# Key projections of a graph-transformer layer: replicated by matrix products on TensorE, or written to device memory and read back twice

### Which function is being tuned?

```python
# x is the result of layers 0 to 2, (4096, 128); H, C = 4, 32
q = (x @ Wq + bq).reshape(n, H, C)
k = (x @ Wk + bk).reshape(n, H, C)
v = (x @ Wv + bv).reshape(n, H, C)
attn = einsum('nhc,mhc->hnm', q, k) / sqrt(C)      # masked where adj == 0, then softmax over m
out = einsum('hnm,mhc->hnc', alpha, v)             # then transposed to (n, C*H)
x_r = x @ Ws + bs
beta = sigmoid(concat([out, x_r, out - x_r]) @ Wb)
return layernorm(x + beta * x_r + (1 - beta) * out)
```

### Which lines change?

The products with `spread`, the constant itself and its load are gone, as is the copy `x3c` of x ahead of the transposes. VectorE and ScalarE write the high and low keys to `k_out` as before, and two transfers per block put them into a new tensor `k_dram` in device memory, twice the 128 x 4096 float32 values in all. After every second block four transfers, one per head, read 1024 columns of 64 rows of it into `keys`, each of the 64 rows twice (4 x 128 x 4096 float32 values in all). They are issued behind the stores of the odd block and wait until the keys of both blocks have landed. The scores of the first row block wait for the quarter of the keys that they read. Further: the queries are read with the high part and the low part each repeated, since the order of the key rows is now (high, low, high, low); x is saved in 16 transfers during layer 2 and not in one after it; the first two loads of adjacency rows for the mask are issued earlier, and the others behind the stores of a block; the first transpose and the first key product are placed inside the last round of layer 2; the order of the VectorE work of a block is key, value, skip, query.

```diff
@@ -143,6 +143,7 @@
         var_e = sb("var_e", [P, CT])
         rstd = sb("rstd", [P, CT])
         rest_dram = nc.dram_tensor("rest_dram", (2, HC, P, HW), F32, kind="Internal").ap()
+        k_dram = nc.dram_tensor("k_dram", (HEADS, 2 * C, N), F32, kind="Internal").ap()
         q_dram = nc.dram_tensor("q_dram", (2, HEADS * C, N), F32, kind="Internal").ap()
@@ -204,15 +205,14 @@
                  [xb[:, i * N // 2:(i + 1) * N // 2].bitcast(BF16) for i in range(HT)]]
         rows3 = [sb(f"rows3_{k}", [P, QW], F32, l3) for k in range(2)]
         qs = [sb(f"qs{h}", [P, HW], F32R, l3) for h in range(HEADS)]
+        early = ExitStack()
+        x3t = [sb(f"x3t{b}", [D, CW], F32, early) for b in range(2)]
+        early.close()
         score = [sb(f"score{b}", [P, N], F32, l3) for b in range(2)]
         prep = ExitStack()
-        x3t = [sb(f"x3t{b}", [D, CW], F32, prep) for b in range(2)]
         skip_out = [sb(f"skip_out{b}", [P, CW], F32, prep) for b in range(2)]
         q_out = [sb(f"q_out{b}", [P, 2, CW], F32R, prep) for b in range(2)]
-        x3c = [sb(f"x3c{b}", [P, CW], F32, prep) for b in range(2)]
         k_out = [sb(f"k_out{b}", [P, 2, CW], F32R, prep) for b in range(2)]
-        spread_f = sb("spread_f", [P, HEADS, 2, P], F32, prep)
-        spread = sb("spread", [P, HEADS, 2, P], F32R, prep)
         prep.close()
         probt = sb("probt", [P, NT, HW], F32, l3)
         rest_in = sb("rest_in", [P, 2, HW], F32, l3)
...
@@ -327,8 +326,8 @@
         CHAIN01 = (23, 17)
         FIN2 = 7
         FIN3 = 8
-        PPA, PPD = 4, 6
-        PPM = 8
+        PPA, PPD = 2, 4
+        PPM = 4
...
@@ -468,6 +467,10 @@
                 src = one(a_rows[bass.ds(HT * jj + i, 1), :, :])
                 sp.dma_start(rows2[i][:, :], src).then_inc(rows2_in[i], 16)
+            def save_x3(jj):
+                sp.wait_ge(x3_done, jj + 1)
+                sp.dma_start(rest_dram[1, jj, :, :], xb[:, HW * jj:HW * jj + HW]).then_inc(x3_saved, 16)
+
             def body2(jj, b):
                 for u in range(UNITS):
                     if u == 0 and inside(jj, HC) and not (isinstance(jj, int) and jj == 0):
@@ -481,6 +484,8 @@
                         wait(sp, mix_done, 2 * (n - 3))
                         src = a_cols[bass.ds(jj - 1, 1), :, 4 * u:4 * u + 4, :].rearrange("o p m n -> (o p) m n")
                         sp.dma_start(cols2[u % 4][:, :, :], src).then_inc(cols2_in[u % 4], 16)
+                    if u == 6 and inside(jj - 3, HC):
+                        save_x3(jj - 3)
             for i in range(HT):
@@ -495,12 +500,11 @@
                 body2(jj, 0)
-            sp.wait_ge(turn2, 2 * UNITS * HC)
             def load_q(jj, h):
-                src = q_dram[:, C * h:C * h + C, bass.ds(HW * jj, HW)]
-                for pair_ in range(2):
-                    dst = qs[h][2 * C * pair_:2 * C * pair_ + 2 * C, :].bitcast(F32)
+                for w in range(2):
+                    src = q_dram[w:w + 1, C * h:C * h + C, HW * jj:HW * jj + HW].broadcast_to([2, C, HW])
+                    dst = qs[h][2 * C * w:2 * C * w + 2 * C, :].bitcast(F32)
                     sp.dma_start(dst, src).then_inc(q_in[h], 16)
             def load_rows3(jj, n):
@@ -512,30 +516,42 @@
                 src = rest_dram[:, bass.ds(jj, 1), :, :].rearrange("w o p n -> (o p) w n")
                 sp.dma_start(rest_in[:, :, :], src).then_inc(rest_loaded, 16)
+            sp.wait_ge(turn2, 2 * UNITS * (HC - 1))
             for n in range(2):
                 load_rows3(0, n)
-            sp.wait_ge(x3_done, HC)
-            sp.dma_start(spread_f[:, :, :, :], a["spread"]).then_inc(spread_in, 16)
-            sp.dma_start(rest_dram[1, :, :, :].rearrange("c p n -> p c n"),
-                         xb[:, :].rearrange("p (c n) -> p c n", n=HW)).then_inc(x3_saved, 16)
+            for jj in range(HC - 2, HC):
+                save_x3(jj)
+
+            def load_keys(k):
+                cols = slice(QW * k, QW * k + QW)
+                for b in range(2):
+                    sp.wait_ge(k_saved[b], 32 * (k + 1))
+                for h in range(HEADS):
+                    src = k_dram[h:h + 1, :, cols].broadcast_to([2, 2 * C, QW])
+                    sp.dma_start(keys[h][:, cols].bitcast(F32), src).then_inc(keys_in[k], 16)
             for j in range(NC):
                 b = j % 2
+                sp.wait_ge(pp_dve, PPD * j + 1)
+                for w in range(2):
+                    sp.dma_start(k_dram[:, C * w:C * w + C, CW * j:CW * j + CW],
+                                 k_out[b][:, w, :].bitcast(F32)).then_inc(k_saved[b], 16)
+                sp.wait_ge(pp_dve, PPD * j + 3)
+                sp.dma_start(rest_dram[0, 2 * j:2 * j + 2, :, :].rearrange("c p n -> p c n"),
+                             skip_out[b][:, :].rearrange("p (c n) -> p c n", c=2)).then_inc(skip_saved[b], 16)
+                sp.wait_ge(pp_dve, PPD * j + 4)
+                sp.dma_start(q_dram[:, :, CW * j:CW * j + CW].rearrange("w p n -> p w n"),
+                             q_out[b][:, :, :].bitcast(F32)).then_inc(q_saved[b], 16)
+                if b == 1:
+                    load_keys(j // 2)
                 if j + 2 < HT * NQ:
                     sp.wait_ge(mask_done, j + 1)
                     load_rows3(0, j + 2)
-                sp.wait_ge(pp_dve, PPD * j + 4)
-                for c in range(2):
-                    dst = one(rest_dram[0, 2 * j + c:2 * j + c + 1, :, :])
-                    sp.dma_start(dst, skip_out[b][:, c * HW:(c + 1) * HW]).then_inc(skip_saved[b], 16)
-                sp.dma_start(q_dram[:, :, CW * j:CW * j + CW].rearrange("w p n -> p w n"),
-                             q_out[b][:, :, :].bitcast(F32)).then_inc(q_saved[b], 16)
-                if j == 1:
+                if 1 <= j <= HEADS:
                     sp.wait_ge(q_saved[0], 16)
-                    for h in range(HEADS):
-                        load_q(0, h)
+                    load_q(0, j - 1)
             projections_over(sp)
-            sp.wait_ge(x3_saved, 16)
+            sp.wait_ge(x3_saved, 16 * HC)
             load_rest(0)
             def step3(jj):
@@ -708,6 +724,11 @@
                         turn(r + 1, 1, v, 1, parity)
                     if before:
                         mix_product(r - 1, (v - 1) % UNITS, 1, (parity + (v == 0)) % 2)
+                    if (jj, u) == (HC + 1, 2):
+                        pe.wait_ge(fin2, FIN2 * (HC - 1))
+                        turn_x3(0)
+                    if (jj, u) == (HC + 1, 4):
+                        project_k(0)
                     if u == 5 and inside(jj - 2, HC):
                         pe.wait_ge(agg2_out, jj - 1)
                         for i2 in range(HT):
@@ -716,56 +737,52 @@
             pe.wait_ge(lo_done, NC)
             pe.wait_ge(hi_done, NC)
-            lagged(pe, HC, 2, body2)
-
-
-            pe.wait_ge(fin2, FIN2 * (HC - 1))
-            def project(j, b):
-                c = 1 - b
+            def turn_x3(j):
+                pe.wait_ge(x3_done, HC // NC * (j + 1))
+                wait(pe, x3t_done, j)
+                for i in range(CT):
+                    mm = pe.transpose(sums[:, i * P:(i + 1) * P], xb[:, CW * j + i * P:CW * j + (i + 1) * P], ident[:, :])
+                mm.then_inc(x3_turn, 1)
+
+            def project_k(j):
+                pe.wait_ge(x3t_done, j + 1)
+                if j > 0:
+                    pe.wait_ge(pp_dve, PPD * (j - 1) + 1)
+                pe.matmul(turned[1][:, :], wk[:, :], x3t[j % 2][:, :], start=True, stop=True).then_inc(pp_mm, 1)
+
+            def project(j):
+                c = j % 2
                 def rows(o, w, taken):
-                    wait(pe, pp_dve, PPD * (j - 2) + taken)
+                    wait(pe, pp_dve, PPD * (j - 1) + taken)
                     for i in range(CT):
                         mm = pe.matmul(o[:, i * P:(i + 1) * P], x3t[c][:, i * P:(i + 1) * P], w[:, :],
                                        start=True, stop=True)
                     mm.then_inc(pp_mm, 1)
-                if inside(j - 1, NC):
-                    pe.wait_ge(x3t_done, j)
-                    rows(turned[0], wv, 4)
-                    if isinstance(j, int) and j == 1:
-                        pe.wait_ge(fin2, FIN2 * HC)
-                    wait(pe, pp_dve, PPD * (j - 2) + 2)
-                    pe.matmul(turned[2][:, :], wk[:, :], x3t[c][:, :], start=True, stop=True).then_inc(pp_mm, 1)
-                    rows(turned[1], ws, 3)
-                if inside(j, NC):
-                    pe.wait_ge(x3c_done, j + 1)
-                    wait(pe, x3t_done, j)
-                    for i in range(CT):
-                        mm = pe.transpose(sums[:, i * P:(i + 1) * P], x3c[b][:, i * P:(i + 1) * P], ident[:, :])
-                    mm.then_inc(x3_turn, 1)
-                if inside(j - 1, NC):
-                    pe.wait_ge(pp_dve, PPD * (j - 1) + 1)
```

(108 more changed lines are left out.)

### Where does the old version spend its time?

The page is one execution under the profiler, slowest core; times in us unless marked ns, Lnnn a source line. Parts: engine busy times, 40 slices in busy tenths (PEclk is TensorE's granted clock), DMA queues, the critical chain, the costliest instruction groups (busy, mean ns, idle before and its releaser), DMA issues.

```text
span 2047.4 us, 37451 instructions
## 1 busy us (share of the span) xinstructions
PE 1992.8 (97%) x14080; PEld 1515.3 (74%) x14080; DVE 1750.1 (85%) x3583; ACT 1338.0 (65%) x1651; POOL 697.7 (34%) x384
## 2 busy tenths in 40 slices
PE   8999989989999999999899999999999999999997
PEld 3444578867888888888667777777777777777775
DVE  5998889977888888887588999999999999999896
ACT  0000168755445444453479999999999999999996
POOL 1331242320000000000463555565555464645421
PEclk9999999999999999999999999999999999999999
DMA  9888889957777777774642322332322322322300
GB/s 365 316 302 295 304 314 346 362 212 281 261 276 265 257 257 255 278 263 150 215 146 66 97 75 72 98 98 64 101 68 78 99 88 74 92 78 79 98 13 6
DMA packets 104624, 366.69 MB, mean 179 GB/s; under 512 B 9088, under 2 KB 31104, under 8 KB 100352
## 3 DMA queue, kind: packets, MB, share of 16 engines
q1 hardware_dynamic: 103680, 362.20, 50.9%
q0 software_dynamic: 768, 2.10, 0.3%
HBM read 353.78 MB, written 10.49 MB: 178 GB/s over the span
## 4 chain that ended last, share of the span: by engine, by line
PE 86%; DVE 7%; POOL 3%; ACT 2%; DMA 1%; issue 1%; SPq 1%; ACTq 0%; DVEq 0%; POOLq 0%
PE turned L789 23%; PE pair L772 13%; PE sums L806 12%; PE pair L607 10%; PE turned L670 5%; PE turned L679 5%; PE sums L679 5%; DVE low L1246 3%; PE pair L574 3%; PE pair L572 3%; PE pair L573 3%; PE sums L815 1%; POOL rstd L1081 1%; POOL var_e L1079 1%; PE pair L600 1%
## 5 line engine op out<-in xcount | busy, mean ns | idle before, releaser
L789 PE MATMUL turned<-ident,score 128*128 128x128 f32 x4096 | 525.8, 275 | 0.5 <-ACT probt L1023 0.4
L1014 ACT ACTIVATE score<-score,negmax 128x2048 f32<-128x2048 f32 x256 | 512.7, 2005 | 16.0 <-DVE negmax L1486 7.3
L789 PEld LDWEIGHTS turned<-ident,score 128*128 128x128 f32 x4096 | 464.9, 142 | 73.5 <-issue 36.1
L1023 ACT COPY probt<-turned 128x512 f32<-128x512 f32 x704 | 372.2, 593 | 75.6 <-PE turned L789 71.2
L1473 DVE CUSTOM_DVE_ANT_0 score<-pair,mask 128x1024 f32<-128x1024 f32 x256 | 306.9, 1219 | 30.2 <-PE pair L772 29.0
L1473 DVE CUSTOM_DVE_ANT_0 score<-pair,xb 128x1024 f32<-128x1024 f32 x256 | 307.0, 1218 | 29.4 <-PE pair L772 29.4
L772 PE MATMUL pair<-keys,qs 128*128 128x512 f32 x1024 | 327.5, 428 | 3.2 <-DVE qmax L1473 2.2
L1079 POOL TENSOR_SCALAR var_e<-mv 128x2 f32<-128x2 f32 (+1 forms) x48 | 40.2, 837 | 809.9 <-DVE mv L1415 460.8
L1136 POOL TENSOR_SCALAR mask<-rows 128x1024 bf16<-128x1024 f32 x64 | 232.5, 3633 | 94.5 <-DMA rows<-in_adj_rows 91.2
L1136 POOL TENSOR_SCALAR xb<-rows 128x1024 bf16<-128x1024 f32 x64 | 232.5, 3633 | 77.5 <-DMA rows<-in_adj_rows 74.0
L1370 DVE SCALAR_TENSOR_TENSOR mix<-cols,dis,turned 128x256 f32<-128x256 f32 x512 | 222.2, 476 | 37.6 <-PE turned L670 35.8
(11 more groups left out here) (139 smaller groups left out, 2743.0 us busy)
## 6 DMA issues: line engine op xcount, KB each, us to landing
raw<-in_adj_cols SPq DMA_DIRECT2D x128, 1024.0 KB, 5.0
rows<-in_adj_rows SPq DMA_DIRECT2D x32, 2048.0 KB, 7.7
cols<-in_adj_cols SPq DMA_DIRECT2D x128, 512.0 KB, 4.8
rows<-in_adj_rows SPq DMA_DIRECT2D x128, 512.0 KB, 4.4
qs<-q_dram SPq DMA_DIRECT2D x128, 64.0 KB
q_dram<-q_out SPq DMA_DIRECT2D x8, 512.0 KB, 3.5
rest_in<-rest_dram SPq DMA_DIRECT2D x16, 256.0 KB, 5.8
xa<-in_x SPq DMA_DIRECT2D x4, 512.0 KB, 10.8
```

Of the source, the lines that this page charges most:

```text
L789: mm = pe.transpose(turned[slot][:, m * P:(m + 1) * P], score[s % 2][:, t * P:(t + 1) * P], ident[:, :])
L1014: act.activation(score[s % 2][:, m], score[s % 2][:, m], ACT.Exp, bias=negmax3[:, s % 2:s % 2 + 1], accum_out=den3[:, h, half_, i:i + 1]). ...
L1023: act.copy(probt[:, 4 * q:4 * q + 4, i * P:(i + 1) * P], turned[bank_no[STEPS * jj + s, q] % 3][:, :].rearrange("p (m n) -> p m n", m=4))\
```

### How fast was the old version?

| | |
|---|---|
| median of 3 runs | 2047.5 us (2046.76 to 2047.82) |
| the profiled execution's own time | 2049.21 us |
| its span | 2047.4 us, granted TensorE clock 0.99 of full speed |
| busy TensorE / weight loads / VectorE / ScalarE / GpSimd | 97% / 74% / 85% / 65% / 34% |
| projection stage | begins at about 977 us, first scores of layer 3 at 1037.7 us |

### What happened to the run time?

New time over old: 1.0943, so slower.

| | median of the runs | against before on the same chip |
|---|---|---|
| before | 2047.59 us (2046.76 to 2047.82) | |
| changed | 2242.05 us (2239.95 to 2243.39) | 1.0943 times, 95% interval 1.0930 to 1.0956 |

A forecast was written before the change was run, and what follows sets the result against it. Transfers were taken to bound the stage: 22.8 MB landing 63 to 68 us after about 983, plus landing and dry queues, put the first exponential at 1050 to 1057, not 1043.4; 9 us added gave 2056.5 us, range 2048 to 2068.

The forecast's parts named there:

- Slower, by the transfers: Projection stage: transfers outweigh TensorE's savings, adding 6 to 14 us, taken as 9; slower by over 0.2% had chance 0.69.
- The way named as the strongest to the other side: Stage: transfers overlap at over 400 GB/s, TensorE binds, exponential at 1034, 2038 us in all; faster by over 0.2%: 0.12.
- The bytes: Stage's transfers: keys out 4.2 MB and in 8.4, queries 4.2, skip 2.1, adjacency rows 3.1, other 0.8: 22.8 MB.
- The rate at full share: Stage's transfers: 335 GB/s at full DMA share, 363 in the fullest stretch, so last keys land 63 to 68 us after 983.
- The gaps: End of the stage's transfers: some 2 us for the last landing, a few us of queues left dry by SyncE's waits.
- The stops for stores: Stage: stops for the spread constant and for the stores go, bringing its end forward by some 5 us more.
- The pace without spread products: Each of the stage's eight blocks: about 5 us between value products, where it was 5.9.
- All later work shifts and nothing in it changes: From the attention stage's first exponential on: starts at 1050 to 1057, not 1043.4; later work shifts along, nothing gets shorter.

### Why was the prediction wrong: the transfers did not use all the DMA engines?

The main cause of the measured 2242 us against 2047.6 is that each key read has an outer axis of 2 and so ran on 2 of the 16 DMA engines: 51 GB/s at a DMA share of 0.13, 41 us for each quarter of the keys, with SyncE's program and every later transfer held up behind it. With nothing changed but the form of the reads (two transfers of 64 rows per head) the kernel took 2112.7 us, so this is worth about 130 of the 194 us. The second cause is the key stores' outer axis of 4 heads: with these written by head as well, it took 2081.7 us, 31 us less (the stores alone were not changed). The query reads, again with an outer axis of 2, were worth another 5 to 7 us (2077.0 us with them split too, on another chip, and a stage of 88.1 us against 95.5). The smaller parts of the change (the earlier saves of x, the new order of loads and products) were not run alone; in the changed kernel VectorE finished layer 2 at 982.75 us, 0.9 later than before, so that little was lost ahead of the stage.

The Trainium skill, "DMA: Bandwidth & Descriptors", section "Why a DMA increments its semaphore by 16 and not by 1", says how many engines a transfer gets: the largest number up to 16 that divides the slowest axis (of a length over 1) of both sides. The shares agree: 0.13 for an axis of 2, 0.27 where mainly stores with an axis of 4 should be left, 0.81 to 1.01 for axes of 16 and 64 with other transfers among them. The same page of the Trainium skill, in "Rules for kernel authors", names a leading broadcast axis of stride 0 as an example of an outermost axis that confines a transfer to at most as many engines as it is long. The runs agree, and show that the count matters and not the stride: an outer axis of 2 without a stride of 0 took 2242.7 us, one of 16 with a stride of 0 took 2112.6.

Step by step:

- **Slower, by the transfers: right in direction, far off in size.** The forecast was 2056.5 us, with 8 chances in 10 for 2048 to 2068; the sum had 22.8 MB at 335 to 363 GB/s. The 335 is the rate of the stage before the change (208 GB/s at a share of 0.62) scaled up to a full share, the 363 a stretch that had one. The sum thus priced every new transfer as if it ran on all engines; it asked how many bytes a transfer moves and never over how many engines it is spread. This is the step that failed: at 51 GB/s the 8.4 MB of key reads alone take 165 us. The way named as the strongest to the other side, transfers that overlap so well that TensorE binds (2038 us), did not come, and none of the ways considered had a transfer on few engines.
- **The trace of the kernel before had the sign.** Its query reads have the same outer axis of 2. It shows this for them (first the row of their issue, with start and duration in us; then a stretch of 5 us inside, whose last two numbers are the DMA share and the GB/s):

```profile
997.59 7.90 SPq L504 DMA_DIRECT2D qs<-q_dram  x8
```

```profile
1000.00:1005.00 5.00, 5.00 (x29) 3.77 (x28) 3.17 (x5) 3.13 (x6) 0.98 (x1) 1.00 0.13 41
```

  Eight small transfers took SyncE 7.9 us to issue, and the chip moved 41 GB/s at a share of 0.13. No such row entered the sum. At 41 GB/s the 8.4 MB of key reads come to 205 us, which is of the size of the measured 194.
- **The bytes: right.** 22.8 MB forecast; the kernel with reads and stores on all engines moved 250 GB/s for 92 us, 23.0 MB.
- **The rate at full share: too high.** With all engines at work the stage ran at 281 GB/s per full share and not 335 (82 us and not 68), as the key reads gave 223 to 235 GB/s at shares of 0.96 to 1.00. With one read of 128 different rows in place of two of the same 64 it was 247 to 266. Why they stay below the 382 of adjacency rows and stores in the same stage was not settled.
- **The gaps: too small.** The forecast had some 2 us for the last landing and a few us of dry queues; it came to 10 us, 11% of the 92. SyncE waited 19.3 us in all for stores to land before it could issue key reads.
- **The stops for stores: they did not go.** The forecast let the blocks run on without waits for stores. In the changed kernel ScalarE waited 115.9 us for key stores to land before it could write the next keys, and with reads and stores on all engines still 29.5 us in four stops.
- **The pace without spread products: right.** Forecast about 5 us a block, measured 4.98 us between two blocks that no transfer held up, 5.9 before.
- **All later work shifts and nothing in it changes: right.** The first exponential started 192.3 us later, the median is 194.5 us higher.

The direction does not rest on the few engines alone: with all engines in use the change still costs 1.3 to 1.6% (2077.0 and 2081.7 us), not the forecast 0.4%, by the lower rate, the gaps and the stops.

### What carries over to other kernels?

Before pricing a transfer by its bytes, look at the outermost axis of both of its sides: a leading 2 or 4 (a broadcast, a pair, the heads) left most DMA engines idle here, and splitting such a transfer into parts that begin with 32 or 64 rows cost only more issues (5.0 us of SyncE's time for eight key reads). The sign in this profile was a DMA share that stayed near 2/16 or 4/16 while engines waited, with long issue times in SyncE's queue; and the transfer that a wait names may only stand behind the one at fault. A store with a read back also moves its bytes twice over and waits for a landing in each round: here it replaced 0.9 us of a 5.9 us block (5.9 to 4.98) by more transfer time than the stage had to spare, even on all engines.

### What was not expected of the hardware?

- SyncE is held up by transfers on few engines: behind four reads on 2 engines (18.81 us to issue) a single row load, of a form that took 0.33 us to issue in the kernel before where the queues were free (at 1021.43 us), took 9.94 us.
- Reads of the stored keys had 223 to 235 GB/s at shares of 0.96 to 1.00, where adjacency rows and stores in the same kernel had 382 at 1.00. A full DMA share alone does not give the rate. On 2 engines the keys came at 26 GB/s per engine (52 in all), on 16 at 14 to 15, so that it was not an engine's own pace that held them to 235.
